# Stacks of query, key and maxima parts copied within SBUF instead of through DRAM

## The edit

The DRAM scratch tensors and the semaphores of their stores are gone. Each of the 12 blocks of a stack (2 halves x 6 slots) is copied by one DMA from 64 partitions of `parts` to 8 partitions of the stack, 32 KB each; the maxima rows are copied by 6 DMAs of one row each. For this the channels are permuted within each half (half, channel, head) instead of over all heads. Waits on the stores become waits on the stacks.

```diff
-            K_PARTS, Q_PARTS = ((0, 0, 0), (1, 1), (2,)), ((0, 1, 2), (0, 1), (0,))
+            K_PARTS, Q_PARTS = (0, 0, 0, 1, 1, 2), (0, 1, 2, 0, 1, 0)
-            def store_parts(p, scr, plan, s):
-                slot = 0
-                for run in plan:
-                    n = len(run)
-                    src = parts[p][:, run[0]:run[0] + 1, :].to_broadcast([P, n, S]) if run[0] == run[-1] else \
-                        parts[p][:, 0:n, :]
-                    sp.dma_start(scr[slot:slot + n].rearrange("s p n -> p s n"), src).then_inc(s, 16)
-                    slot += n
-
-            def load_stack(dst, scr, s):
-
-                rows_ = scr.rearrange("s (d e t) n -> e (s d) t n", d=HD, e=2)
+            def stack(dst, p, plan, s):
                 for e in range(2):
-                    sp.dma_start(dst[64 * e:64 * e + MROW, :, :], rows_[e]).then_inc(s, 16)
-
-            def stack_q(r, l, p):
-                sp.wait_ge(q_stored[p], 16 * 3 * (2 * r + l + 1))
-                load_stack(qst[p], qscr[p], q_stacked[p])
+                    for slot, j in enumerate(plan):
+                        r0 = 64 * e + HD * slot
+                        sp.dma_start(dst[r0:r0 + HD, :, :], parts[p][64 * e:64 * e + 64, j, :]).then_inc(s, 16)
...
                     for p in range(LANES):
                         sp.wait_ge(q_split, nth(r, p) + l * LANES + r * LANES)
-                        store_parts(p, qscr[p], Q_PARTS, q_stored[p])
-                        if p > 0:
-                            stack_q(r, l, p - 1)
-                    stack_q(r, l, LANES - 1)
+                        stack(qst[p], p, Q_PARTS, q_stacked[p])
                     for p in range(LANES):
                         sp.wait_ge(m_split, nth(r, p) + l * LANES + r * LANES)
-                        sp.dma_start(mscr[p], mparts[p][:, :, :]).then_inc(m_stored[p], 16)
-                        sp.wait_ge(m_stored[p], 16 * (2 * r + l + 1))
                         for e in range(2):
-                            sp.dma_start(qst[p][64 * e + MROW:64 * e + KROWS, :, :],
-                                         mscr[p][8 * e:8 * e + 8].rearrange("t j n -> j t n")).then_inc(m_stacked[p], 16)
+                            for j in range(3):
+                                r0 = 64 * e + MROW + j
+                                sp.dma_start(qst[p][r0:r0 + 1, :, :],
+                                             mparts[p][8 * e:8 * e + 8, j, :]).then_inc(m_stacked[p], 16)
...
             def keys(r, l):
+                if r == 0 and l == 0:
+                    sp.wait_ge(pool_const, 4)
                 for p in range(LANES):
                     sp.wait_ge(k_split[l], nth(r, p))
-                    store_parts(p, kscr[l][p], K_PARTS, k_stored[p])
-                for p in range(LANES):
-                    sp.wait_ge(k_stored[p], 16 * 3 * (2 * r + l + 1))
-                    sp.wait_ge(pool_const, 4)
-                    load_stack(kst[l][p], kscr[l][p], k_stacked[p])
+                    stack(kst[l][p], p, K_PARTS, k_stacked[p])
...
-                act.wait_ge(k_stored[p], 16 * 3 * (2 * r + l + 1))
+                act.wait_ge(k_stacked[p], 16 * 2 * SPLITS * (2 * r + l + 1))
...
-                    src = src.rearrange("p k (h d) -> p k h d", d=HD)
-                    dst = dst.rearrange("p k (d h) -> p k h d", d=HD)
+                    src = src.rearrange("p k (e t d) -> p (k e) t d", e=2, d=HD)
+                    dst = dst.rearrange("p k (e d t) -> p (k e) t d", e=2, d=HD)
```

More of the change, by code:

```diff
@@ L218, in dram @@
             return nc.dram_tensor(name, shape, dt, kind="Internal").ap()
-        kscr = [[dram(f"kscr{l}{p}", (SPLITS, P, S), BF16) for p in range(LANES)] for l in range(2)]
-        qscr = [dram(f"qscr{p}", (SPLITS, P, S), BF16) for p in range(LANES)]
-        mscr = [dram(f"mscr{p}", (H, 3, S), BF16) for p in range(LANES)]
         idscr = dram("idscr", (E, CAP), I32)
@@ L239, in decoder @@
         mv_psum, mv_ready = sem("mv_psum"), sem("mv_ready")
-        k_stored = [sem(f"k_stored{p}") for p in range(LANES)]
         k_stacked = [sem(f"k_stacked{p}") for p in range(LANES)]
@@ L247, in decoder @@
         q_high, q_rest, q_mid = sem("q_high"), sem("q_rest"), sem("q_mid")
-        q_stored = [sem(f"q_stored{p}") for p in range(LANES)]
         q_stacked = [sem(f"q_stacked{p}") for p in range(LANES)]
@@ L252, in decoder @@
         m_neg, emx_ready = sem("m_neg"), sem("emx_ready")
-        m_stored = [sem(f"m_stored{p}") for p in range(LANES)]
         m_stacked = [sem(f"m_stacked{p}") for p in range(LANES)]
@@ L531, in split @@
                 if r > 0:
-                    pool.wait_ge(q_stored[p], 16 * 3 * 2 * r)
+                    pool.wait_ge(q_stacked[p], 16 * 2 * SPLITS * 2 * r)
                 src = ytmp[p][:, :]
@@ L595, in _ @@
             act.activation(sgn[:, 0:2], cols[:, CSQ:CSQ + 2], ACT.Sign)
-            copy(qk_perm.rearrange("p k (d h) -> p k h d", d=HD), qk_rows.rearrange("p k (h d) -> p k h d", d=HD))
+            copy(qk_perm.rearrange("p k (e d t) -> p (k e) t d", e=2, d=HD),
+                 qk_rows.rearrange("p k (e t d) -> p (k e) t d", e=2, d=HD))
             act.activation(svs, svrow, ACT.Sign).then_inc(act_setup, 1)
@@ L811, in score_tile @@
                         pe.wait_ge(mv_ready, LANES * (r + 1))
-                    pe.wait_ge(q_stacked[p], 16 * 2 * (2 * r + l + 1))
-                    pe.wait_ge(k_stacked[p], 16 * 2 * (2 * r + l + 1))
+                    pe.wait_ge(q_stacked[p], 16 * 2 * SPLITS * (2 * r + l + 1))
+                    pe.wait_ge(k_stacked[p], 16 * 2 * SPLITS * (2 * r + l + 1))
                 wait(pe, s_maxed, n - 1)
@@ L824, in st_tile @@
                 if v == 0:
-                    pe.wait_ge(m_stacked[p], 16 * 2 * (2 * r + l + 1))
+                    pe.wait_ge(m_stacked[p], 16 * 2 * 3 * (2 * r + l + 1))
                 wait(pe, exp_done, n - 1)
@@ L1286, in attention @@
                         dve.wait_ge(k_psum, r * 2 * LANES + LANES + p + 1)
-                        dve.wait_ge(q_stored[p], 16 * 3 * (2 * r + 1))
+                        dve.wait_ge(q_stacked[p], 16 * 2 * SPLITS * (2 * r + 1))
                         split(p, work_ps[p][:, S:2 * S], cols[:, CK + 1:CK + 2], k_split[1])
```

## The program it belongs to

```python
q = split_heads(query @ Wq.T + bq)          # (b, 16, 256, 8)
k = split_heads(key @ Wk.T + bk)
v = split_heads(value @ Wv.T + bv)
scores = jnp.einsum('bhqd,bhkd->bhqk', q, k) / np.sqrt(HEAD_DIM)
# second layer only: scores = where(mask == 0, -1e-09, scores)
weights = jax.nn.softmax(scores, axis=-1)
out = jnp.einsum('bhqk,bhkd->bhqd', weights, v)
```

## Baseline

| | |
|---|---|
| Time, median of three | 939.09 us |
| Profiled execution, time / span | 940.7 us / 939.0 us |
| TensorE busy | 682.8 us (73%) |
| VectorE busy | 495.9 us (53%) |
| ScalarE busy | 292.3 us (31%) |
| GpSimd busy | 143.1 us (15%) |
| Mean granted TensorE clock | 0.658 of full |
| Hardware DMA queue | 45,600 packets, 34.85 MB |
| Loads of the key stacks from DRAM | 32 of 192 KB, 4.4 us from issue to landing |
| Loads of the query stacks | 32 of 192 KB, 3.4 us |
| Store of one lane's maxima | 16 of 24 KB, 1.5 us |

### Its profile

One profiled execution on the slowest core, in us unless ns is written; L12 is line 12 of the kernel. 1 busy time (PEld: TensorE's weight loads), 2 busy tenths in 40 slices (PEclk: granted clock), 3 DMA queues, 4 the chain that ended last, 5 costly groups with the idle time before them and its releaser, 6 DMA issues.

```text
span 939.0 us, 11143 instructions
## 1 busy us (share of the span) xinstructions
PE 682.8 (73%) x3740; PEld 351.5 (37%) x3740; DVE 495.9 (53%) x1792; ACT 292.3 (31%) x648; POOL 143.1 (15%) x243
## 2 busy tenths in 40 slices
PE   2345699986956998977468999698589898642571
PEld 2342233333841233336223333387323332432561
DVE  1895844515667555436586451544585653386231
ACT  1322143453030434345314345401315436220110
POOL 4635000010020000015200001001200001002574
PEclk9975555555885667787557555556558959655776
DMA  6318400000004000001742000000310000300122
GB/s 170 96 51 219 116 24 3 2 2 0 1 18 119 4 1 3 25 1 51 198 114 47 3 3 0 1 1 1 92 45 3 3 3 1 90 0 1 31 37 23
DMA packets 48473, 37.66 MB, mean 40 GB/s; under 512 B 6024, under 2 KB 43552, under 8 KB 48416
## 3 DMA queue, kind: packets, MB, share of 16 engines
q1 hardware_dynamic: 45600, 34.85, 13.9%
q0 software_dynamic: 2816, 2.10, 1.7%
HBM read 20.80 MB, written 16.13 MB: 39 GB/s over the span
## 4 chain that ended last, share of the span: by engine, by line
PE 51%; DVE 27%; issue 6%; ACT 5%; POOL 5%; DMA 3%; SPq 2%; POOLq 0%; DVEq 0%; ACTq 0%
PE st_ps L833 9%; PE score_ps L818 6%; PE o_ps L850 5%; PE st_ps L829 5%; PE t_ps L850 5%; DVE mx L1223 3%; PE lane_ps L1007 3%; DVE rest L1227 2%; DVE ytmp L1227 2%; PE lane_ps L868 2%; DMA out<-oT,ids 2%; POOL out L569 2%; ACT probs_all L625 2%; PE t_ps L859 2%; POOL inv_root L522 2%
## 5 line engine op out<-in xcount | busy, mean ns | idle before, releaser
L625 ACT ACTIVATE probs_all<-st_ps 128x512 f32<-128x512 f32 x256 | 149.6, 597 | 181.7 <-PE st_ps L833 179.1
L818 PE MATMUL score_ps<-kst_all,qst_all 48*128 48x256 bf16 x512 | 139.6, 385 | 41.4 <-DVE mx L1223 13.8
L833 PE MATMUL st_ps<-qst_all,kst_all 51*128 51x256 bf16 x512 | 128.0, 351 | 4.9 <-ACT probs_all L625 4.5
L520 POOL TENSOR_SCALAR shift<-mv_all 128x4 f32<-128x4 f32 (+1 forms) x32 | 7.7, 239 | 678.7 <-DVE mv_all L1196 678.1
L1223 DVE TENSOR_REDUCE mx<-score_ps 128x2 f32<-128x512 f32 x128 | 83.9, 687 | 20.6 <-PE score_ps L818 16.8
L818 PEld LDWEIGHTS score_ps<-kst_all,qst_all 48*128 48x128 bf16 x512 | 46.1, 116 | 106.6 <-DVE mx L1223 44.4
L833 PEld LDWEIGHTS st_ps<-qst_all,kst_all 51*128 51x128 bf16 x512 | 39.3, 109 | 74.4 <-issue 49.2
L850 PE MATMUL t_ps<-probs_all,vx 128*9 128x256 f32 x512 | 49.7, 524 | 14.6 <-DVE turned L1258 14.6
L829 PE MATMUL st_ps<-mbias,identb 128*128 128x512 bf16 x128 | 59.8, 467 | 0.7
L1227 DVE CUSTOM_DVE_ANT_0 ytmp<-score_ps,mask 128x256 bf16<-128x256 f32 x128 | 49.1, 421 | 14.5 <-PE score_ps L818 14.0
L1227 DVE CUSTOM_DVE_ANT_0 rest<-score_ps,mask 128x256 bf16<-128x256 f32 x128 | 49.1, 420 | 11.6 <-PE score_ps L818 11.3
(11 more groups left out here) (442 smaller groups left out, 1152.4 us busy)
## 6 DMA issues: line engine op xcount, KB each, us to landing
kst_all<-kscr SPq DMA_DIRECT2D x32, 192.0 KB, 4.4
qst_all<-qscr SPq DMA_DIRECT2D x32, 192.0 KB, 3.4
kscr<-parts SPq DMA_DIRECT2D x16, 192.0 KB, 2.1
qscr<-parts SPq DMA_DIRECT2D x16, 192.0 KB, 3.0
kscr<-parts SPq DMA_DIRECT2D x16, 128.0 KB, 2.1
qscr<-parts SPq DMA_DIRECT2D x16, 128.0 KB, 2.9
w2n<-in_L_ffn_W SPq DMA_DIRECT2D x1, 1024.0 KB, 10.2
th<-in_ctx SPq DMA_DIRECT2D x8, 128.0 KB, 2.4
```

Source lines behind the costliest of these rows:

```text
L625: act.activation(probs[v % 8][:, :, :], st_ps[v % 2][:, :], ACT.Exp, scale=SCALE).then_inc(exp_done, 1)
L818: ins = mm(score_ps[u % 2][:, S * i:S * i + S], qst[p][r0:r0 + MROW, t, P * qt:P * qt + P], kst[l][p][r0:r0 + MROW, t, :], start=True, sto ...
L833: ins = mm(st_ps[v % 2][:, S * i:S * i + S], kst[l][p][r0:r0 + KROWS, t, P * kt:P * kt + P], qst[p][r0:r0 + KROWS, t, :], start=(l == 0), ...
```

## Timing with the edit

The kernel now needs 7.7% more time.

The changed kernel takes 1011.59 us (median of 12 executions, 998.88 to 1028.95) against 937.77 us for the kernel before in the same comparison (925.72 to 949.34). The ratio is 1.0765, 95% interval 1.0702 to 1.0828: slower by some 7.7%. The execution profiled has a span of 998.6 us, 59.6 more than the profile before.

What follows compares the result with a forecast made beforehand. It took TensorE and VectorE to stand still until lane 0's stack is complete in SBUF. Gains of 9.8 us for stacks and 1.6 for maxima, 11.4 in all, turn 939 into 928 us, range 915 to 943.

Steps and rivals of the forecast that it cites:

- one issue should cost about 0.40 us: SyncE's queue: each of the 12 stack copies was priced at 0.40 us, from pairs of loads taking 0.80 us.
- The first stack of an attention: Start of each attention: 12 x 0.40 + 2 = 6.8 us would replace waits of 9.8 and 8.7 us.
- the landing of 2 us: End of a stack's copies: 2 us taken for 32 KB to land, as a small copy landed within 1.5 us.
- the gain of 9.8 us: First query stacks of both attentions: 3.0 + 1.9 us saved a round, 9.8 us in both rounds.
- the whole 9.8 and 8.7 us: First query store to first score matmul, first and second attention: TensorE and VectorE were said to stand still throughout.
- The key stacks were said to have slack: Key stacks and the other lanes' stacks: said to have slack, with round 0's 48 key copies ending at about 120 us.
- The maxima were to gain 0.4 us at each place: Maxima rows: 1.5 us of store and landing go, four issues of 0.29 come; 1.6 us gained over four places.
- The queue was to be free at 96.7 us: SyncE's queue, round 0: 48 issues end at 96.7 us, before lane 0's maxima, ready at 101.2 less 3 us gained.
- The other side: Issuing queue: at 0.60 us an issue, no gain at the start, maxima delayed, about 965 us; slower by over 2%: 0.11.

## Looking back

### Why the prediction was wrong

It forecast 928 us, a gain of about 11; the time is 7.7% above that of before. The main cause is the issuing time of SyncE's queue. Copying a stack within SBUF takes 12 issues instead of 5, and each costs 0.65 us from start to start. Four lanes' query stacks hold the queue for 31.5 us, and lane 0's maxima, ready at 103.0 us, are sent at 110.96. With eight dummy copies of 256 B put behind each lane's query stack and each lane's key stores in the kernel before, the time rose by 5.1% (ratio 1.0512), and lane 0's maxima were sent 9.2 us late, with no stack copied within SBUF.

- The step that failed: "one issue should cost about 0.40 us". That number came from loads out of DRAM (0.80 us for two, 0.57 for two small ones). The new copies have both ends in SBUF, and cost 0.61 us and a gap of 0.04. The trace of before held such copies, three rows of biases of 0.8 KB each, which took 1.88 us to issue, 0.59 each (median) and the gaps. They have the form of the new copies, and the loads have not:

```profile
33.38 1.88 SPq L379 DMA_DIRECT2D rows<-probs_all  x3
```

- The first stack of an attention was to be there 6.8 us after its first issue. It took 9.7 and 9.6 us, against 9.8 and 8.7 before. 12 x 0.65 = 7.8 and a landing of 1.8 to 1.9 give that; the landing of 2 us was right, the issues were not. So the gain of 9.8 us did not come. The forecast also read the whole 9.8 and 8.7 us as standstill; in the profile before, TensorE was idle for 4.46 and 3.42 us of them.
- The key stacks were said to have slack. In the queue they had none: 48 key copies stand ahead of the query copies. In round 0 these started at 79.40 us instead of 77.48, and in round 1 TensorE waited 12.2 us for the query stack (4.9 before).
- The maxima were to gain 0.4 us at each place (1.5 us less four issues of 0.29 is 0.34). With them alone copied within SBUF, six issues of 0.69 us and the landing made the way from their turn to their first use 1.6 us longer than store, wait and load in the first attention and 0.3 in the second. That kernel still took 909 us against 934 (ratio 0.967), at a higher granted clock, 0.673 to 0.706 against 0.649 to 0.674; why the clock differed stays open.
- The queue was to be free at 96.7 us, ahead of the maxima; it was free at 110.9. Of the 14.2 us between, 12.3 are the same wrong price times 48 and 1.9 the later start. Here it costs most: 52.5 us in six waits, four for lane 0 (7.3 to 9.4 us each) and two for lane 1, behind the second layer's key copies. With the maxima sent from GpSimd's queue those waits fell to 2.4 us and the median was 970 us (951 to 993); with the key stacks put back through DRAM lane 1's waits were gone and the ratio was 1.044; with the query stacks put back lane 0's fell to 1.9 us at most and the ratio was 1.0005, from two executions of a kernel whose times spread from 936 to 987 us.
- The other side was named with its mechanism: at 0.60 us an issue, 48 end at 106.3, and the kernel takes about 965 us. The measured price was a little above it, and slower by over 2% had been given a chance of only 0.11. That estimate was still short, since it took 5 us a time at lane 0 and hardly anything for lane 1 and the stack of round 1.

The bytes helped little: the queue's traffic fell from 34.85 to 21.88 MB, and from the end of a first stack's last issue to the first matmul it took 1.8 us instead of 3.3 to 3.4, which the longer issuing ate up. Between the two profiles the loss is 60 us, of which the waits named make 56; the medians are 74 us apart; the other 14 no row assigns, and executions of one kernel differ by more than that with the granted clock.

### What to carry to other kernels

Count DMA issues and multiply by the issue time of the same form (both ends in SBUF, or one in DRAM), read from the trace, even from a transfer elsewhere in the kernel that seems not to matter. Then lay these times end to end on the queue that issues them, and ask which urgent small transfer stands behind them; it can go to another queue, or ahead. Fewer bytes and one landing less did not pay here, because the queue that issued the copies was full.

### What the runs showed of the hardware

- An issue between SBUF and SBUF costs SyncE's queue 0.59 to 0.63 us for 0.5, 4, 32 or 192 KB; a load from DRAM 0.25 to 0.30 us for 4 or 32 KB. This holds for the forms tried: the load of 1024 KB of weights from DRAM held the queue for 3.52 us. The Trainium skill, page "DMA: Bandwidth & Descriptors", section "Anatomy of one DMA — SWDGE (gpsimd) path", puts the dispatch of a copy issued by GpSimd at about 50 ns and calls descriptor generation small and variable; GpSimd's queue was held 0.51 us a copy here, and the measurement decides.
- The same copies of the maxima, issued by GpSimd, took 0.51 us each and landed in 1.6.
- A change of 1 to 2 us in a chain can come with a change of 15 us in a later stretch through the granted clock: the same 664 matmuls took 121.5 us at a mean grant of 0.68 and 105.9 us at 0.80. In one lane's part of it, TensorE was busy for 29.3 us with 166 matmuls at a grant of 0.65 and for 21.0 us with 166 at 1.00, and the turns of two lanes' maxima lie 31.9 us apart in the first and 24.0 in the second. What moved the grant was not isolated.
